# A graph network whose sums over edges are half count-matrix products, half gathers: destinations under 5120 instead of 4608 by the matrix, the next layer's first four units inside a layer's last gathers, seven buffers of gathered rows instead of four

### Which function is being tuned?

```
# 1: message stage, summed at the source, counts of edges there
h = relu(concat([x[dst], edge_attr]) @ W1a + b1a) @ W1b + b1b
agg = segment_sum(h, src) / max(cnt, 1)
x = layernorm(x + relu(concat([x, agg]) @ W2a + b2a) @ W2b + b2b)
# 2: three convolution layers, with self loops
deg = segment_sum(1, dst) + 1;  dinv = deg ** -0.5
h = relu(x @ lin0_w + lin0_b)
for l in range(3):
    hw = h @ conv_w[l]
    agg = segment_sum(hw[src] * dinv[src] * dinv[dst], dst) + conv_b[l]
    h = relu((agg - mean[l]) * rsqrt(var[l] + eps) * gamma[l] + beta[l])
out = layernorm(x + h @ lin1_w + lin1_b)
```

### What was edited?

The number of dense chunks goes from 9 to 10, so a layer has 70 units and 73 supers (from number 123 on), and the count matrix has 640 groups instead of 576. The 64 new groups take three tiles of 128 edges each, 192 tiles beside 2173. Gathered rows have seven buffers instead of four. The first four units of layers 1 and 2 stand in the list of the layer before, one after each of the third to sixth of its last eight supers; each waits until its chunk of the accumulator has been set for the next layer. In every layer no super stands between the first three units of the list. Three constants move to memory of the early stages, and three tiles of the last layer share memory with tiles that only the other layers use. The seven buffers take the place that this frees.

```diff
-RING = 4
+RING = 7
+AHEAD = 4
+FORE = 3
-    return chunks * CHUNK, supers + -supers % RING
+    return chunks * CHUNK, supers + -supers % (2 * RING)
-        self.dense_chunks = max(1, nodes * 9 // 12500)
+        self.dense_chunks = max(1, nodes * 10 // 12500)
-        self.items, ahead = [], 0
-        for u in range(len(self.units)):
-            self.items.append(("unit", u))
-            while ahead < len(gathers) and (ahead + 1) * len(self.units) <= (u + 1) * (len(gathers) - TAIL):
-                self.items.append(("super", gathers[ahead]))
-                ahead += 1
-        self.items += [("super", n) for n in gathers[ahead:]]
+        body = max(0, len(gathers) - TAIL)
+        def items(own, later):
+            listed, taken, fore = [], 0, min(FORE, len(own) - 1)
+            for i, u in enumerate(own):
+                listed.append(("unit", u))
+                while (taken + 1) * (len(own) - fore) <= (i + 1 - fore) * body:
+                    listed.append(("super", gathers[taken]))
+                    taken += 1
+            for i, n in enumerate(gathers[taken:]):
+                listed.append(("super", n))
+                if 2 <= i < 2 + later:
+                    listed.append(("ahead", i - 2))
+            return listed
...
+        later = min(AHEAD, self.dense_chunks) if len(gathers) >= TAIL and TAIL >= AHEAD + 2 else 0
+        if not all(stages(items(own, later), later)[2] for own in (every, every[later:])):
+            later = 0
+        self.layers = []
+        for layer in range(LAYERS):
+            listed = items(every[later if layer > 0 else 0:], later if layer < LAYERS - 1 else 0)
+            self.layers.append((listed, *stages(listed, 0)[:2]))
...
-        x1, x1_bias, res, y = sb("x1", [P, 2] + spread[1:]), sb("x1_bias", spread), sb("res", spread), sb("y", spread)
+        x1, x1_bias, y = sb("x1", [P, 2] + spread[1:]), left, g_rows
+        res = hs_c[:, :].rearrange("p (q n) -> p q n", q=QUARTERS)
...
+                def add_ahead(u):
+                    dve.wait_ge(acc_ready, layer * NCHUNK + plan.order.index(plan.units[u][1]) + 2)
+                    add_unit(layer + 1, u)
...
-                for (kind, x), due in zip(plan.items, plan.due):
-                    multiply(layer, x) if kind == "unit" else sum_super(x)
+                items, dues, _ = plan.layers[layer]
+                for (kind, x), due in zip(items, dues):
+                    if kind == "unit":
+                        multiply(layer, x)
+                    elif kind == "ahead":
+                        multiply(layer + 1, x)
+                    else:
+                        sum_super(x)
```

More of the change, by code:

```diff
@@ L117, in __init__, with ready @@
         gathers = range(self.gathered, self.supers)
-        self.items, ahead = [], 0
-        for u in range(len(self.units)):
-            self.items.append(("unit", u))
-            while ahead < len(gathers) and (ahead + 1) * len(self.units) <= (u + 1) * (len(gathers) - TAIL):
-                self.items.append(("super", gathers[ahead]))
-                ahead += 1
-        self.items += [("super", n) for n in gathers[ahead:]]
-        whole_at = {c: self.items.index(("super", n)) for c, n in self.ends.items()}
-        whole_at |= {c: self.items.index(("unit", len(self.units) - self.dense_chunks + c)) for c in range(self.dense_chunks)}
+        body = max(0, len(gathers) - TAIL)
[11 more added lines that the diff above has]
+            return listed
+        def ready(listed):
+            at = {c: listed.index(("super", n)) for c, n in self.ends.items()}
+            return at | {c: listed.index(("unit", len(self.units) - self.dense_chunks + c)) for c in range(self.dense_chunks)}
+        every = range(len(self.units))
+        whole_at = ready(items(every, 0))
         self.order = sorted(whole_at, key=lambda c: (whole_at[c], c))
-        self.whole_at = whole_at
         span = self.blocks * P
@@ L133, in __init__, with stages @@
         self.pass_needs = [max(max(reach(x)) for x in self.pass_order[:i + 1]) for i in range(self.passes)]
[L135 to L139, removed]
+        def stages(listed, later):
+            due, begin, last, at, ages = [[] for _ in listed], -2, len(listed) - 1, ready(listed), {}
+            for j, c in enumerate(self.order):
+                begin = max(at[c], begin + 2)
+                for age in range(STAGES):
+                    due[min(begin + age, last)].append((age, j))
+                    ages[age, j] = min(begin + age, last)
+            fits = all(listed.index(("ahead", u)) > max(ages[2, self.order.index(u)], max(ages[3, j] for j in range(self.pass_needs[0]))) for u in range(later))
+            return due, at, fits
+        later = min(AHEAD, self.dense_chunks) if len(gathers) >= TAIL and TAIL >= AHEAD + 2 else 0
[5 more added lines that the diff above has]
+            self.layers.append((listed, *stages(listed, 0)[:2]))
 def build(nc, nodes, edges, ins, out):
@@ L169, in build @@
         ones = sb("ones", [P, P])
-        triangle = sb("triangle", [P, P])
         iota_w = sb("iota_w", [P, WINDOW])
@@ L175, in build @@
         eps = sb("eps", [P, 1])
-        w1x = sb("w1x", [P, FEATURES])
         w1b = sb("w1b", [P, FEATURES])
@@ L185, in build @@
         b1g_r = sb("b1g_r", [P, FEATURES])
-        b1a_r = sb("b1a_r", [P, FEATURES])
         b1b_r = sb("b1b_r", [P, FEATURES])
@@ L209, in build @@
             sb_early("degree", [P, NP])
+            for name in ("triangle", "w1x", "b1a_r"):
+                sb_early(name, [P, P])
             sb_early("key_all", [P, plan.columns])
@@ L1406, in add_super @@
                     pick_narrow(layer, n + 2)
+                items, dues, whole_at = plan.layers[layer]
+                def add_ahead(u):
+                    dve.wait_ge(acc_ready, layer * NCHUNK + plan.order.index(plan.units[u][1]) + 2)
+                    add_unit(layer + 1, u)
                 def scale_whole(layer, j):
-                    kind, x = plan.items[plan.whole_at[plan.order[j % NCHUNK]]]
+                    kind, x = items[whole_at[plan.order[j % NCHUNK]]]
                     if kind == "unit":
@@ L1417, in narrow @@
                     pick_narrow(layer, plan.gathered + n)
-                for (kind, x), due in zip(plan.items, plan.due):
-                    add_unit(layer, x) if kind == "unit" else add_super(x)
+                for (kind, x), due in zip(items, dues):
+                    if kind == "unit":
+                        add_unit(layer, x)
+                    elif kind == "ahead":
+                        add_ahead(x)
+                    else:
+                        add_super(x)
                     for age, j in due:
```

### What did one profiled run look like?

How to read it: one execution, slowest core, us unless ns; L and a number is a source line. 1 busy time by engine, 2 the same in 40 slices (tenths; PEclk the granted TensorE clock), 3 DMA queues, 4 the chain that set the end, 5 groups by cost and what they waited for, 6 DMA issues and landing times. The chain is left out here.

```text
span 6102.4 us, 98222 instructions
## 1 busy us (share of the span) xinstructions
PE 4707.5 (77%) x30022; PEld 2982.6 (49%) x30022; DVE 3523.9 (58%) x11940; ACT 1319.1 (22%) x2738; POOL 4494.7 (74%) x3602
## 2 busy tenths in 40 slices
PE   3777677777777777777774879998589997699995
PEld 2555455555555555555553534444344444344443
DVE  4787778877777878878774823233422233323334
ACT  0122223333333333333332510000100001000002
POOL 2788878888888788888885457776577775677776
PEclk7999999999988998999887989999799999799997
DMA  8566667767777777777776868776577876478785
GB/s 309 101 112 114 113 118 133 126 125 135 131 135 139 135 145 131 145 134 142 137 142 153 252 219 278 264 268 229 162 243 253 285 255 223 157 256 281 262 272 154
DMA packets 754253, 1123.84 MB, mean 184 GB/s; under 512 B 110383, under 2 KB 636848, under 8 KB 729597
## 3 DMA queue, kind: packets, MB, share of 16 engines
q0 software_dynamic: 321856, 316.86, 30.8%
q1 hardware_dynamic: 272628, 609.56, 30.7%
q10 hardware_dynamic: 159306, 191.59, 9.2%
HBM read 821.75 MB, written 295.91 MB: 183 GB/s over the span
## 5 line engine op out<-in xcount | busy, mean ns | idle before, releaser
L891 POOL DMA_INDIRECT sums<-total,target x1568 | 2531.1, 1614 | 564.3 <-issue 332.2
L1321 POOL DMA_INDIRECT c_rows<-t_table,src_all x1896 | 1823.2, 962 | 748.9 <-issue 613.2
L1476 PE MATMUL c_dense<-c_a_part,c_t_part 128*128 128x512 bf16 x7938 | 1769.8, 383 | 28.8 <-DMA c_t_part<-t_table 28.8
L784 PE MATMUL ps_a<-key_at,low_at 128*128 128x448 bf16 x4346 | 947.9, 364 | 608.3 <-ACT a_out L841 407.2
L1476 PEld LDWEIGHTS c_dense<-c_a_part,c_t_part 128*128 128x128 bf16 x7938 | 775.2, 99 | 965.0 <-issue 87.5
L784 PEld LDWEIGHTS ps_a<-key_at,low_at 128*128 128x128 bf16 x4346 | 408.6, 104 | 1090.3 <-issue 586.3
L1360 DVE TENSOR_TENSOR acc<-acc,c_dense 128x512 f32<-128x512 f32 x189 | 129.9, 688 | 1298.1 <-PE c_dense L1476 1298.1
L713 DVE TENSOR_SCALAR key_at<-iota_k,key_all 128x784 bf16<-128x784 f16 x2173 | 825.4, 436 | 0.0
L753 PE MATMUL ps_rows<-mixed_w,mixed 128*128 128x128 f32 x3136 | 653.3, 292 | 177.6 <-DVE pick L672 177.6
L841 ACT ACTIVATE a_out<-ps_a 128x448 bf16<-128x448 f32 (+1 forms) x1152 | 509.9, 494 | 988.8 <-PE ps_a L784 987.9
L710 DVE TENSOR_TENSOR low_at<-iota_b,low_all 128x384 bf16<-128x384 bf16 (+3 forms) x679 | 394.9, 582 | 445.6 <-PE ps_a L784 257.5
(11 more groups left out here) (180 smaller groups left out, 3478.6 us busy)
## 6 DMA issues: line engine op xcount, KB each, us to landing
c_a_part<-a_matrix SPq DMA_DIRECT2D x189, 1792.0 KB
a_matrix<-a_out ACTq DMA_DIRECT2D x72, 1568.0 KB, 6.6
index_b<-index SPq DMA_DIRECT2D x196, 512.0 KB
mixed<-in_attrT SPq DMA_DIRECT2D x196, 256.0 KB
c_rows<-t_table,src_all POOLq DMA_INDIRECT x1896
c_t_part<-t_table SPq DMA_DIRECT2D x21, 1344.0 KB, 14.8
part<-sums SPq DMA_DIRECT2D x100, 258.0 KB, 5.9
sums<-total,target POOLq DMA_INDIRECT x1568
```

What stands on the lines that cost most here:

```text
L784: last = nc.tensor.matmul(ps_a[g][:, :, :].rearrange("p a w -> p (a w)"), low_at[:, j % 2, q, :], key_at[:, j % 2, q, bank[0] * plan.part: ...
L891: pool.indirect_dma_start(sums[k], bass.IndirectOffsetOnAxis(ap=target[:, b, q:q + 1], axis=0), total[:, b, q, :], None, compute_op=ALU.ad ...
L1321: pool.indirect_dma_start(rows[:, m % RING, q, :], None, t_tables[layer % 2], bass.IndirectOffsetOnAxis(ap=src_all[:, at], axis=0)).then_i ...
L1476: last = nc.tensor.matmul(ps_d[U % 2][:, :].rearrange("f (k d) -> f k d", d=NODES_A), t_part[:, G % 2, h, piece * FEATURES:(piece + 1) * F ...
```

### What were the times without the change?

| | before |
|---|---|
| time, median of 3 (lowest to highest) | 6086.06 us (6079.39 to 6090.39) |
| profiled execution | 6104.22 us, span 6102.4 us |
| busy PE / PEld | 77% / 49% |
| busy DVE / ACT / POOL | 58% / 22% / 74% |
| granted PE clock, mean | 0.911 |
| HBM read / written | 821.75 MB / 295.91 MB |

### Faster or slower?

The edit cost 0.57% of the run time.

The changed kernel takes 6118.74 us, the median of six runs (6107.76 to 6140.39), beside 6085.01 us of the kernel before in the same comparison: a ratio of 1.0057 with an interval of 1.0041 to 1.0072. It is slower by a little over half a per cent, where the prediction had it faster. Its profiled execution took 6114.52 us. That of the kernel before took 6104.22 us, 19 us above its median, so the two profiles differ by 10 us where the medians differ by 34.

What follows compares the result with a forecast made beforehand. The prediction took POOL to bound the layers, PE close behind, with the bound passing to PE. Layers at -40 us and the message stage at +15 us gave 6062 us, range 6005 to 6120.

Steps and rivals of the forecast that it cites:

- the price of the added tiles: Message stage: 192 more tiles mean 140 us of PE work; with slack beside POOL a tenth is charged, +15 us.
- The strongest way to the other side: PE's projection-chain waits stay, added tiles are half exposed, PE's 170 us outweigh recovered idle time: 6125 us; slower given 0.29.
- The forecast for the layers: Layers 0, 1, 2: +30, -25 and -45 us, sum -40 us, from recovering PE's idle time.
- The bound passed from POOL to PE: In the layers: POOL would need some 735 us a layer and PE 790, so PE becomes the bound.
- the 60 us of POOL's time per layer: In each layer: six supers fewer take 60 us off POOL; the gain is PE's idle time instead.

### Why was the prediction wrong?

**The cause of the measured outcome.** The tenth chunk adds 64 batches of counts (a batch is up to four tiles of 128 edges that are spread and counted together) to the message stage, and that stage got 74 us longer (3149.9 instead of 3075.8 us from first to last scatter), more than the 54 us that the three layers got shorter in the same profile. The batches cost this not by their work but mainly by a loop: DVE spreads a batch into one of two buffers, PE counts it, and with four or five batches in a super (1024 edges, eight scatters) DVE reaches the picks, the matrices by which PE builds the next super's rows, too late for POOL. POOL's idle time in front of scatters that wait for the totals went from 47.1 to 143.0 us. With a third buffer DVE's waits for PE's counts fell from 298.9 to 167.4 us, PE's for DVE's picks from 173.6 to 107.5, and POOL's for the totals to 49.5. With the 64 new groups left out of the counting and the layers unchanged the kernel took 6033.5 us; with all of them and a third buffer it took 6039.9 us, beside 6118.7; and the kernel before with nothing but 60 batches more, by splitting, took 6163.7 us instead of 6088.7. Numbers of tiles and of copies were each brought back to those of before by itself, and the stage stayed at 3145 and 3152 us.

**The step that failed: the price of the added tiles.** The prediction counted 192 tiles, 140 us of PE work, said that PE and DVE have slack beside POOL, and charged a tenth, 15 us. What was paid is 74 us between first and last scatter, 64 us at the first gather. The 140 us didn't show as work either: PE's busy time on the counts grew by 28.6 us (947.9 to 976.5), since its mean matmul went from 364 to 349 ns, while its waits for ACT's copies ahead of them grew by 65 us (407.2 to 472.5). By busy shares, 74% for PE and 78% for DVE in that stage, there is slack, but the two engines take turns: DVE's idle time ahead of the spreading was in good part waiting for PE's counts (257.5 us before, 298.9 after, over all batches), PE's was waiting for ACT's copy and for DVE's tiles. Slack of that sort took up little of what was added. The unit was wrong too: the prediction priced tiles, and what counts is how many times per super the buffer is handed over. That wait was in the profile before, where idle time ahead of the spreading ended with PE's counts; the prediction has no term for it.

**The strongest way to the other side** was named in the prediction, with added tiles half exposed, ten chunks in the projections' chain and 6125 us. The time was close to that, but only one of its two reasons held: the idle time in the layers was recovered, and the added counts did cost about half of their 140 us (74), but by handovers and not by exposed work. That the figure is near is luck.

**The layers were sized about right.** The forecast for the layers was -40 us (+30, -25, -45 for layers 0, 1, 2), and the profile has -54 (+15, -17, -52). The bound passed from POOL to PE as said: in the chain of work that ended last POOL's share fell from 22% to 9% of the span and PE's rose from 5% to 25%. From 5400 to 5900 us, in layer 2, PE was busy for 465 of 500 us before and for all 500 after:

```profile
5400.00:5900.00 500.00, 464.99 (x3161) 238.23 (x3159) 151.29 (x624) 26.75 (x59) 378.86 (x398) 0.96 0.80 272
```

```profile
5400.00:5900.00 500.00, 500.00 (x3358) 254.06 (x3356) 152.15 (x616) 24.82 (x54) 379.05 (x398) 1.00 0.83 289
```

But POOL's columns, 379 us for 398 gathers in both, say that it too runs without a break there, so in layer 2 both are at their pace. Layer 2 is shorter by what POOL saves: its gathers take 738 us instead of 799, while its start waits for the last store of layer 1. POOL waited 130.5 us for such stores instead of 54.9, and four units of the next layer now stand in PE's list ahead of the last projections. With nine chunks and the same four units it waited 88.0 us, so they are at most a part of it.

**Where the gain in the layers came from.** Ten chunks alone made the layers 2552.5 us long, beside 2550.0: no gain, since PE's seven units more made POOL wait 261 us for free buffers. Seven buffers and the new order with nine chunks gave 2506.0 us, and both together 2495.7. These are single profiles: the kernel before with split batches, whose layers are the same, took 2543.2 us for them, and the kernels with ten chunks and the rest of the change lie between 2488.9 and 2496.0, so a difference of 10 us is hardly clear of the spread. So the 60 us of POOL's time per layer that the tenth chunk saves bring some 10 us in all, and only with the other buffers; the buffers and the order bring some 40. What each of these two does by itself, the buffers and the units of the next layer, was not run. Nor was the third buffer of spread tiles in the kernel with nine chunks, so how much of its 79 us would be there without the tenth chunk is open; the supers of before with four batches took 15.8 us and those with three 15.6, which suggests that little is left.

**The same wait again and again.** The Trainium skill, Perfetto Trace Analysis, section Optimization Strategy, says that the same gap repeating on the engine that should be saturated can mean too few buffers for the next tile. This trace agrees in part, if one starts at POOL. It has 81 waits for the totals between 400 and 3100 us, 45 of them over 0.35 us (0.30 us stands ahead of most scatters anyway) and the longest 5.6, so they come back but aren't the same each time, and the shortage lies two engines away, in DVE's buffers.

### What carries over to other kernels?

Slack of an engine that trades buffers with another isn't free room: before work is put beside a saturated engine, look at what ends the helpers' idle time, and count handovers per round, not work. Where work is dealt out in lumps, look at the rounds with the most lumps too, not only at the mean: of the 69.5 us that the third buffer took off supers 20 to 190, 39.5 came from the 23 supers with five or six batches and 30 from the 148 with three or four. When a change moves work from one stage to another, measure the stages apart: a kernel with only one of the parts showed at once that the tenth chunk was the loss and the rest the gain.

### What did the runs show of the hardware?

PE's lower clock made some supers longer still, but over the stage it isn't the reason for the 74 us. In the super with five batches that took 19.95 us the first two batches' six matmuls took 1.16 us each, and after waits of 1.07 us for ACT's copy the next ones took 2.12 us. PE in the changed kernel:

```profile
2329.85 1.16 PE L814 MATMUL ps_a<-key_at,low_at 128*128 128x448 bf16 x6 [0.30 <-PE ps_total L842]
2332.07 1.16 PE L814 MATMUL ps_a<-key_at,low_at 128*128 128x448 bf16 x6 [1.07 <-ACT a_out L871]
2334.29 2.12 PE L814 MATMUL ps_a<-key_at,low_at 128*128 128x448 bf16 x6 [1.07 <-ACT a_out L871]
2337.47 2.12 PE L814 MATMUL ps_a<-key_at,low_at 128*128 128x448 bf16 x6 [1.07 <-ACT a_out L871]
2340.66 2.12 PE L814 MATMUL ps_a<-key_at,low_at 128*128 128x448 bf16 x6 [1.07 <-ACT a_out L871]
2342.57 0.64 PE L783 MATMUL ps_rows<-mixed_w,mixed 128*128 128x128 f32 x2
```

The granted clock from 2334 to 2343 us is 0.51, the lower of the two levels (1.2 of 2.4 GHz), and 0.94 from 2323 to 2331:

```profile
2323.00:2331.00 8.00, 7.68 (x55) 6.47 (x54) 5.57 (x24) 2.52 (x5) 6.78 (x5) 0.94 0.62 101
2334.00:2343.00 9.00, 6.58 (x21) 2.92 (x21) 7.04 (x20) 2.10 (x6) 7.69 (x5) 0.51 0.93 216
```

Each batch counted at the lower level adds 0.96 us. The waits alone don't bring the clock down: in super 107 of the same kernel, and in the super of the rows above (135) in the kernel with three buffers, PE counted five batches with the same four waits of 1.07 us at 1.16 us each. The granted clock was 1.00 through both supers, here number 107:

```profile
1878.17:1896.00 17.83, 12.42 (x82) 8.68 (x82) 13.23 (x45) 6.96 (x17) 13.29 (x8) 1.00 0.63 142
```

At a clock of 1.00 no super with five batches of the changed kernel took more than 18.1 us, and the two in which it fell to 0.74 and 0.75 took 19.95 and 20.47. What decided between them was not found. Over the stage the clock went the other way: from 400 to 3100 us it was 0.92 before, 0.94 in the changed kernel and 0.93 with three buffers. So a lower mean clock explains none of the 74 us. In the stretch from 5400 to 5900 us, where PE had no gaps any more, it was 1.00, beside 0.96 before. The Trainium skill, TensorE: Matmul & The Clock Gate, section What's actually happening, says that the default state is throttled and activity releases the throttle. The trace agrees in that stretch of layer 2; the supers of the message stage with the same waits and different clocks don't show it.
